# Padding stacked low-rank factors from 48 to 128 rows

### What does this kernel compute?

```python
w_up = dequant4bit(w_up_q, w_up_scale).T        # (q - 7.5) * scale
y1 = x1 @ w_up + b_up + x1 @ w_up_lora_a @ w_up_lora_b
x2 = jax.nn.relu(y1)
w_down = dequant4bit(w_down_q, w_down_scale).T
y2 = x2 @ w_down + b_down + x2 @ w_down_lora_a @ w_down_lora_b
```

### Which lines change?

The array of factors on the host gets 80 rows of zeros below its 48. The tile `lora` has all 128 partitions, and ScalarE's copy takes all 128 rows of the staging tile. The low-rank matmuls, which take their rows from `lora`, thus have 128 rows; the loads of the slices, which take their height from the array, have 128 rows too. The rows that are overwritten with low parts stay the same.

```diff
-    lora = part(states_r, 0, LORA_COLS)[0:STACK]
+    lora = part(states_r, 0, LORA_COLS)
...
-            act.copy(lora[:, s * W:(s + 1) * W], stage[u % STAGES][0:STACK]).then_inc(lora_hi_ready, 1)
+            act.copy(lora[:, s * W:(s + 1) * W], stage[u % STAGES]).then_inc(lora_hi_ready, 1)
...
-        "lora": np.concatenate([lora] * 3), "b_up": f["b_up"].reshape(HT, P).T, "b_down": f["b_down"].reshape(1, D),
+        "lora": np.concatenate([lora] * 3 + [np.zeros((P - STACK, LORA_COLS), np.float32)]),
+        "b_up": f["b_up"].reshape(HT, P).T, "b_down": f["b_down"].reshape(1, D),
```

### What does the profiler show before the change?

The page is one execution under the profiler, slowest core; times in us unless marked ns, Lnnn a source line. Parts: engine busy times, 40 slices in busy tenths (PEclk is TensorE's granted clock), DMA queues, the critical chain, the costliest instruction groups (busy, mean ns, idle before and its releaser), DMA issues.

```text
span 402.8 us, 5154 instructions; the slowest of 8 cores (397.2 to 402.8 us)
## 1 busy us (share of the span) xinstructions
PE 370.3 (92%) x1734; PEld 298.3 (74%) x1734; DVE 304.2 (76%) x497; ACT 183.1 (45%) x319; POOL 239.9 (60%) x186
## 2 busy tenths in 40 slices
PE   5688997999999998889799999879998999999996
PEld 3677886978778777678688887667786777777785
DVE  4888789788887777779889898686979868656422
ACT  3345554355367668663444444523544333313120
POOL 1735675967777738655434553354329979877650
PEclk9599998999999999999999999989999999999999
DMA  7981000001001113260303004056117998757102
GB/s 193 321 288 54 0 2 0 1 2 52 2 0 42 64 52 104 56 232 2 104 25 133 26 5 130 11 155 171 53 44 163 167 250 175 183 170 186 47 0 104
DMA packets 21802, 37.96 MB, mean 94 GB/s; under 512 B 3120, under 2 KB 3888, under 8 KB 21776
## 3 DMA queue, kind: packets, MB, share of 16 engines
q1 hardware_dynamic: 21776, 37.64, 34.6%
HBM read 36.58 MB, written 1.05 MB: 93 GB/s over the span
## 4 chain that ended last, share of the span: by engine, by line
PE 42%; DVE 34%; ACT 7%; issue 6%; POOL 6%; DMA 3%; SPq 1%; DVEq 0%; ACTq 0%; POOLq 0%
PE bank_st L185 8%; DVE states L919 8%; PE bank_st L187 7%; PE bank_st L186 7%; DVE arena_r L904 4%; DMA w_ring<-in_w_attn 3%; POOL arena L1378 3%; PE bank_tr L185 2%; POOL arena L1360 2%; DVE arena_r L969 2%; PE bank_tr L187 2%; PE bank_tr L186 2%; DVE arena L952 2%; ACT arena_r L1203 2%; DVE arena_r L964 2%
## 5 line engine op out<-in xcount | busy, mean ns | idle before, releaser
L1354 POOL TENSOR_TENSOR w_ring_r<-w_ring,w_ring_r 128x512 fp32r<-128x512 f32 x70 | 97.4, 1403 | 77.3 <-ACT w_ring_r L1141 75.9
L1378 POOL TENSOR_TENSOR arena<-arena,k_decay 128x512 f32<-128x512 f32 (+3 forms) x52 | 54.0, 1062 | 11.4 <-PE bank_st L187 8.5
L1141 ACT CAST w_ring_r<-w_ring 128x512 fp32r<-128x512 f32 x70 | 42.2, 619 | 28.1 <-DVE w_ring L997 25.1
L1360 POOL TENSOR_TENSOR arena<-arena,rot 128x384 f32<-128x384 f32 (+1 forms) x16 | 27.6, 1726 | 31.0 <-DVE rot L891 31.0
L1174 ACT CAST arena_r<-arena 128x1024 fp32r<-128x1024 f32 (+6 forms) x30 | 26.0, 866 | 25.7 <-POOL arena L1378 25.4
L185 PE MATMUL bank_st<-xt_own_r,w_ring_r 128*128 128x512 f32 (+1 forms) x96 | 35.8, 373 | 1.7 <-issue 1.5
L904 DVE TENSOR_TENSOR arena_r<-arena,arena_r 128x1024 fp32r<-128x1024 f32 (+6 forms) x30 | 35.1, 1173 | 2.0 <-ACT arena_r L1174 1.9
L919 DVE SCALAR_TENSOR_TENSOR states<-states,block_decay 128x128 f32<-128x128 f32 x48 | 34.9, 786 | 0.0
L1405 POOL TENSOR_TENSOR kt_own_r<-kt_own,kt_own_r 128x512 fp32r<-128x512 f32 x16 | 26.3, 1645 | 14.0 <-DVE kt_own_r L1008 14.0
L186 PE MATMUL bank_st<-xt_own_r,w_ring_r 128*128 128x512 f32 (+1 forms) x96 | 34.0, 354 | 0.0
L187 PE MATMUL bank_st<-xt_own_r,w_ring_r 128*128 128x512 f32 (+1 forms) x96 | 33.9, 353 | 0.0
(11 more groups left out here) (163 smaller groups left out, 1027.3 us busy)
## 6 DMA issues: line engine op xcount, KB each, us to landing
w_ring<-in_w_attn SPq DMA_DIRECT2D x40, 256.0 KB, 4.5
arena<-in_w_ffn SPq DMA_DIRECT2D x32, 256.0 KB, 4.8
w_ring<-in_w_scale SPq DMA_DIRECT2D x64, 128.0 KB, 4.5
arena<-in_x SPq DMA_DIRECT2D x5, 512.0 KB, 8.8
x_own<-in_x SPq DMA_DIRECT2D x2, 512.0 KB, 12.3
arena<-in_c_q_decay SPq DMA_DIRECT2D x4, 256.0 KB, 4.6
arena<-in_c_mask SPq DMA_DIRECT2D x4, 256.0 KB, 4.1
arena<-in_lora SPq DMA_DIRECT2D x10, 96.0 KB, 2.8
```

Source lines behind the costliest of these rows:

```text
L1141: act.copy(w_hi(p), w_full(p)).then_inc(w_hi_ready, 1)
L1354: pool.tensor_tensor(w_lo(p), w_full(p), w_hi(p).bitcast(F32), ALU.subtract).then_inc(w_lo_pool, 1)
L1360: pool.tensor_tensor(k, k, rot_b(n)[:, c0:W], ALU.add).then_inc(k_added, 1)
L1378: ins = pool.tensor_tensor(dst[:, heads, :], v, dec, ALU.mult)
```

### How fast was the old version?

| What | Before |
|---|---|
| time, median of 3 runs | 404.66 us (403.89 to 405.15) |
| time of the profiled execution, its span | 404.66 us, 402.8 us |
| TensorE matmuls busy | 370.3 us, 92% of the span |
| VectorE, ScalarE, GpSimd busy | 304.2, 183.1, 239.9 us |
| chain that ended last, whole span | PE 42%, DVE 34%, ACT 7%, issue 6%, POOL 6%, DMA 3% |
| loads of `lora` slices | 10 of 96.0 KB, median 2.8 us from issue to landing |
| HBM read | 36.58 MB |

### Faster or slower?

Faster: a run takes 1.6% less time than it did.

The changed kernel takes 398.8 us (median of 4 runs, 398.18 to 399.58) against 404.9 us before (four runs as well, so one more than in the table of before); the ratio is 0.9841, with a 95% interval of 0.9809 to 0.9873, so 5.1 to 7.7 us less.

A forecast was written before the change was run, and what follows sets the result against it. The prediction took TensorE to bound the kernel from about 312 us to the end. From 404.7 us it took 8.6 and 0.5 off and added 1.3 back, giving 396.9 us, range 394.6 to 400.6.

The forecast's parts named there:

- the loss of 0.39 us: Around each 48-row low-rank product in TensorE's dense stream: starts take 1.08 against 0.69 us, put down to the 48 rows.
- 22 low-rank products on TensorE's path: TensorE-bound stretch from about 312 us to the end: 22 products at 0.39 us each, 8.6 us gained.
- the first ten products: Low-rank products before 311.93 us, where VectorE sets the pace: perhaps 0.5 us gained.
- 1.3 us were taken off: Allowance against the gain for larger slice loads, mostly hidden by the staging ring, and steps that may meet GpSimd: 1.3 us.
- the bytes of the wider loads: Ten slice loads grow by 160 KB, six in the busy DMA stretch: 0.8 us each, 5 us together, mostly hidden.
- GpSimd, feared as the next limit: Stretch from 330 us: GpSimd is 17.9 of 20 us busy, so steps 12% shorter may meet it; slack later.
- The feared way to the other side: Gaps not from rows; larger loads hold up staging ring, VectorE, then TensorE, some 4 us: 408 us; slower given 0.05.

### Why was the prediction right, and where it was off?

The main cause of the gain is the height of the low-rank products. TensorE starts a 128-row matmul of 512 columns every 0.23 us; around a 48-row product the distances were 0.32, 0.43 and 0.33 us, and with 128 rows they are 0.23 us each, 0.39 us less per product. With the wide loads kept and the products alone put back to 48 rows, the kernel took 1.0007 times the time before (0.9982 to 1.0033), so nothing of the gain that the timing can resolve comes from elsewhere. Padding to 64 rows gave no gain (0.9985), padding to 96 rows gave distances of 0.22 to 0.24 us as 128 did. The prediction read the loss of 0.39 us and its cause, the rows, off the trace of the kernel before, and it was right.

Why 64 rows cost what 48 do and 96 almost nothing is not shown to the end. The Trainium skill, TensorEngine Tiling (Array Packing), says under Key Properties that changing the tiling mode drains the engine, and lists under Available Configurations row tilings of 128, 64 and 32 rows. A border between 64 and 96 fits that; that these products run in different modes, or that the 0.39 us are a drain, no run here shows. What the traces do show is the weight load: that of a 96-row product began 0.22 us ahead of its matmul, that of a 64-row product only with its matmul, after 0.35 us without a load. TensorE: Matmul & The Clock Gate of the Trainium skill says in Step-by-step that the row count doesn't matter for the timing of a weight load. For the length of the load this trace agrees (0.18 us with 64 rows, 0.19 us with 96 and 128); for when it starts the height did matter here.

The forecast counted 22 low-rank products on TensorE's path, at 0.39 us each: 8.6 us. Where nothing else interfered it came: the 21 steps between the last 22 products took 70.5 us on seven cores before, and 62.4 us on the best core after, 62.3 us on all eight cores once the late factor slices had tiles of their own. That is 8.2 us, and some 0.3 us after the last product.

The forecast of 396.9 us was 1.9 us too low; two smaller terms explain 1.3 us of that, and the rest is less than the interval. Half a microsecond was expected of the first ten products; the chain of the kernel before runs mostly through VectorE there, as the prediction said, and the stretch from the first to the eleventh product went from 36.9 to 37.2 us, so nothing came. And 1.3 us were taken off for wider loads and a busy GpSimd, where the cores gave back 1.8 us on the mean (64.1 us for the 21 steps against 62.3) and up to 3.3. This is the term that was mis-sized, and its reason was wrong as well, so that it came near was luck: with all six late slices and two of the four early ones loaded as 96 KB again, the steps still took 64.1 us on the mean and the ratio was the same (0.9847 against 0.9841).

What held TensorE were the six late slices (of ten) of the low-rank factors. They came through the same four staging tiles as the pieces of 4-bit weights, behind them in the queue, and ScalarE, which copies them between its other work, waited for them 4.2 to 9.0 us per core before and 9.6 to 16.2 us after. The faster steps of TensorE (2.97 us instead of 3.36, with one piece needed in each) have the larger part in that: the mean wait was 6.8 us before, 8.3 us with the wide loads alone, 9.8 us with 128-row products and eight narrow loads, and 12.0 us in the changed kernel. The prediction counted the bytes of the wider loads, mostly hidden by the staging ring, and not what the faster steps would ask of the queue. With the six slices loaded earlier, at the same size and into their own tiles, these waits were gone, the steps took 62.3 us on every core, and the ratio was 0.978 (0.9743 to 0.9817). That kernel freed ScalarE and the staging tiles at once; which of the two counts more was not separated. Some 0.4 of the 1.8 us were not waiting but matmuls at half the clock on two cores (last section).

GpSimd, feared as the next limit at 17.9 of 20 us, wasn't: it was busy for 19.7 of 20 us in the kernel with the slices in their own tiles, while TensorE was busy for all 20.

The feared way to the other side had two conditions: that the gaps do not come from the rows, and that the wide loads hold up the ring and TensorE for some 4 us. The first was false. Of the second a little showed: with 48-row products and wide loads the steps took 71.7 us on the mean instead of 70.7, which the time of the kernel didn't resolve.

### What carries over to other kernels?

Look at the distance from start to start around any matmul that has fewer rows than its neighbours: what it costs stands there, and rows of zeros can be cheaper than the gaps. How many are needed is worth a try: 96 rows did here what 128 did, 64 did nothing. When an engine is sped up by 12%, ask which in-order engine waits for a load in the same stretch, and move small, early-known loads out of the ring that the large ones fill. Read the stretch on every core: one core without waits shows what the change is worth, and the others what takes it back.

### What did the runs show of the hardware?

Heights of 48 and 64 rows between 128-row matmuls cost the same 0.39 us. A height of 96 cost some 0.02 us more than one of 128: 21 steps took 62.7 us on the one core that nothing held up, against 62.3 us.

A wait of TensorE can be followed by slow matmuls, and then it costs more than its length. On core 1 of the changed kernel it waited 1.21 us ahead of 307.15 and 1.83 us ahead of 312.23, both for VectorE; then its granted clock fell to half, 1.2 GHz, as the windows show (same columns as above):

```profile
310.00:312.00 2.00, 0.40 (x2) 0.00 (x0) 1.97 (x2) 0.62 (x1) 2.00 (x2) 1.00 0.57 130
...
313.00:314.00 1.00, 1.00 (x4) 0.79 (x3) 0.96 (x2) 0.00 (x0) 1.00 (x1) 0.50 0.50 148
...
317.00:318.00 1.00, 1.00 (x6) 0.83 (x5) 0.17 (x1) 0.89 (x2) 1.00 (x1) 1.00 1.14 248
```

From 312.80 to 316.21 eight matmuls started 0.43 us apart instead of 0.23, which is 3.4 us for 1.84, so 1.6 us lost: that step took 4.7 us, where the cores that kept their clock needed 3.1. Before the change one core of eight shows the same (a first step of 5.0 us, clock 0.50 from 311 to 314 us). So part of what the late slices gave back was not waiting but slow matmuls after the wait.

The length of the wait alone doesn't decide it. In the changed kernel the clock fell on cores 1 and 2 (waits of 1.21 and 1.83, 1.19 and 1.90 us) and stayed at 1.00 on cores 3 and 4 (1.20 and 1.85, 1.19 and 1.87 us); on the other four the second wait was 1.55 to 1.58 us and the clock stayed. Once the slices had tiles of their own, the waits were 1.2 and 1.6 us and no core's clock fell in that stretch. Before the change it fell on the one core whose second wait was 1.61 us, where the other seven had 1.34 to 1.38. What decides between cores with the same waits, no run here shows.
